# Capped attention: the division of the value bank on VectorE, the second power behind two additions, the choice of experts in pieces

### What is the reference?

```python
q, k = _head_rmsnorm(q, q_gamma), _head_rmsnorm(k, k_gamma)   # x / |x| * (gamma + 1) * 8
sim = jnp.einsum('bhid,bhjd->bhij', q, k)
sim = jnp.tanh(sim / 50.0) * 50.0
attn = jax.nn.softmax(sim * 64 ** (-0.5), axis=-1)
out = jnp.einsum('bhij,bhjd->bhid', attn, v)
...
s = sigmoid(x @ router_w.T) + bias          # 16 experts in 4 groups
gidx = top_k(group_score, 2)[1]             # group score: sum of its two largest s
topk_idx = top_k(masked, 4)[1]              # s of the chosen groups, -1 elsewhere
tw = 2.5 * tw / tw.sum(-1)                  # tw: scores of the chosen four
```

### Which lines change?

The copy of the values to `heads` and GpSimd's multiplication go; VectorE takes the reciprocals to `rec` and then multiplies them by the value bank in PSUM itself, and TensorE waits for that multiplication by the count of emptied banks. GpSimd's second power of a pass moves behind the additions of slots 2 and 3. The comparison of all experts and their ranks are cut in four pieces each, which run in passes 1 to 8 (counted from 0) behind the pair sum of slot 4; the weights follow in pass 9. Ahead of the first pass ScalarE writes the upper parts of the first queries and keys in place of VectorE.

```diff
-    def compare(x, n):
+    def compare(x, n, rows):
         beats = above[:, 0:NT * n * n].rearrange("p (t i j) -> p t i j", i=n, j=n)
-        for i in range(n):
+        for i in rows:
             if i > 0:
                 v.tensor_tensor(beats[:, :, i, 0:i], x[:, :, 0:i], x[:, :, i:i + 1].broadcast_to([P, NT, i]),
...
-    def ranks(n):
+    def ranks(n, tiles):
         beats = above[:, 0:NT * n * n].rearrange("p (t i j) -> p t i j", i=n, j=n)
-        chain.link(v.tensor_reduce(rank[:, 0:NT * n].rearrange("p (t i) -> p t i", i=n), beats, AX.X, ALU.add))
+        chain.link(v.tensor_reduce(rank[:, 0:NT * n].rearrange("p (t i) -> p t i", i=n)[:, tiles, :],
+                                   beats[:, tiles, :, :], AX.X, ALU.add))
...
-        compare(gscore[:, :, :], GROUPS)
-        ranks(GROUPS)
+        compare(gscore[:, :, :], GROUPS, range(GROUPS))
+        ranks(GROUPS, slice(0, NT))
...
-    elif part == "compared":
-        compare(masked[:, :, :], E)
-    elif part == "ranks":
-        ranks(E)
+    elif part in range(4):
+        compare(masked[:, :, :], E, range(E // 4 * part, E // 4 * (part + 1)))
+    elif part in range(4, 8):
+        ranks(E, slice(NT // 4 * (part - 4), NT // 4 * (part - 3)))
...
-        heads = sb("heads", [P, QW])
...
                 if kp == 0 and g * UNITS + i // KP > 1:
-                    pe.wait_ge(heads_done, unit(g, i // KP) - 1)
+                    pe.wait_ge(pp_out, use(g, i, 3) + 1 if i // KP % 2 == 1 else use(g, i, 0) - 3)
...
-            def project_out(n, u, g, v):
+            def project_out(n, u, divided, g, v):
                 bank(n)
-                pe.wait_ge(ot_ready, unit(g, v) + 1)
+                pe.wait_ge(pp_out, divided + 1)
...
-                        project_out(use(g, i, 7), 7, g, 2 * half)
...
-                        project_out(use(g, i, 13), 13, g, 2 * half + 1)
...
-            project_out(use(PAIRS, 0, 1), 1, PAIRS, 0)
+            project_out(use(PAIRS, 0, 1), 1, use(PAIRS, 0, 0), PAIRS, 0)
...
+
+            def first_heads(i):
+                for j, x in enumerate((1, 0)):
+                    act.wait_ge(pp_ps, START + 7 + 2 * i + j)
+                    nc.scalar.activation((Q_hi, K_hi)[x][:, i * CH:(i + 1) * CH], psP[:, j, :], ACT.Copy,
+                                         scale=fac[:, x:x + 1]).then_inc(upper_done, 1)
+
+            act.wait_ge(factor_done, START + 2)
+            first_heads(0)
             for g in range(0, PAIRS):
                 for i in range(SLOTS):
+                    if (g, i) == (0, 1):
+                        first_heads(1)
...
-            def divide(reciprocal, projected):
-                pool.wait_ge(pp_out, reciprocal + 1)
-                pool.wait_ge(pp_ps, projected)
-                nc.gpsimd.tensor_tensor(OT[:, :], heads[:, :], rec[:, :], ALU.mult).then_inc(ot_ready, 1)
-
             def add_keys(g, i):
 
                 pool.wait_ge(pair_done, START + g * SLOTS + i + 1)
...
                 nc.gpsimd.tensor_tensor(a, a, pairs[:, i % 2, :, :], ALU.add).then_inc(sum_done, 1)
...
                     squares(use(g, i, 2), b, 0, groups)
                     norms(0, groups)
-                    divide(use(g, i, 3), use(g, i, 0) - 1)
                     add_keys(g, i + 1)
                     squares(use(g, i, 5), b, 1, groups + 1)
                     normed(b, 0, groups, use(g, i, 0) - 1)
-                    norms(1, groups + 1)
                     add_keys(g, i + 2)
                     add_keys(g, i + 3)
+                    norms(1, groups + 1)
                     normed(b, 1, groups + 1, use(g, i, 0) - 1)
                     add_keys(g, i + 5)
-                    divide(use(g, i, 10), use(g, i, 8))
                     add_keys(g, i + 6)
                     add_keys(g, i + 7)
-            divide(use(PAIRS, 0, 0), use(PAIRS, 0, 0) - 1)
...
-                v.tensor_scalar((Q_hi, K_hi)[x][:, cols], psP[:, u % 2, :], fac[:, x:x + 1], None, ALU.mult)\
-                    .then_inc(upper_done, 1)
                 uppers[0] += 1
+                if uppers[0] > 4:
+                    v.tensor_scalar((Q_hi, K_hi)[x][:, cols], psP[:, u % 2, :], fac[:, x:x + 1], None, ALU.mult)\
+                        .then_inc(upper_done, 1)
                 dve.wait_ge(upper_done, START + uppers[0])
                 v.scalar_tensor_tensor(out=(Q_lo, K_lo)[x][:, cols], in0=psP[:, u % 2, :], scalar=fac[:, x:x + 1],
                                        in1=(Q_hi, K_hi)[x][:, cols], op0=ALU.mult, op1=ALU.subtract).then_inc(pp_out, 1)
...
-            def unit_out(g, n):
-                dve.wait_ge(pv_ps, START + g * SLOTS + KP * (n + 1))
-                dve.wait_ge(ot_ready, unit(g, n) + 1)
-                v.tensor_copy(heads[:, :], psO[:, n % 2, :]).then_inc(heads_done, 1)
...
-            def reciprocals(n, u, g, l):
+            def divide(n, u, g, l):
                 dve.wait_ge(pp_ps, n + 1)
-                dve.wait_ge(ot_ready, unit(g, l))
-                v.reciprocal(rec[:, :], psP[:, u % 2, :]).then_inc(pp_out, 1)
+                if (g, l) == (0, 0):
+                    v.tensor_scalar(OT[:, :], psP[:, u % 2, :], 0.0, None, ALU.mult).then_inc(pp_out, 1)
+                else:
+                    v.reciprocal(rec[:, :], psP[:, u % 2, :]).then_inc(rec_done, 1)
+                    dve.wait_ge(rec_done, unit(g, l))
+                    dve.wait_ge(pv_ps, START + g * SLOTS + KP * l)
+                    v.tensor_tensor(OT[:, :], psO[:, (l + 1) % 2, :], rec[:, :], ALU.mult).then_inc(pp_out, 1)
...
-            routing(nc, m, dve, chain, "compared")
...
-                    if (g, half) != (0, 0):
-                        unit_out(g - 1 + half, 3 - 2 * half)
                     queries_keys(use(g, i, 2), 2, b, 2)
                     norms(0, groups)
                     add_pair(g, i + 1)
-                    reciprocals(use(g, i, 3), 3, g, 2 * half)
-                    if (g, half) == (0, 0):
-                        routing(nc, m, dve, chain, "ranks")
+                    divide(use(g, i, 3), 3, g, 2 * half)
...
-                    unit_out(g, 2 * half)
-                    if (g, half) == (0, 0):
+                    if 0 < 2 * g + half < 9:
+                        routing(nc, m, dve, chain, 2 * g + half - 1)
+                    elif 2 * g + half == 9:
                         routing(nc, m, dve, chain, "weights")
                     heads_out(use(g, i, 9), 9, b, 0, 0)
                     add_pair(g, i + 5)
-                    reciprocals(use(g, i, 10), 10, g, 2 * half + 1)
+                    divide(use(g, i, 10), 10, g, 2 * half + 1)
                     heads_out(use(g, i, 11), 11, b, 1, 1)
                     add_pair(g, i + 6)
...
-            unit_out(PAIRS - 1, 3)
-            reciprocals(use(PAIRS, 0, 0), 0, PAIRS, 0)
+            divide(use(PAIRS, 0, 0), 0, PAIRS, 0)
             add_out(use(PAIRS, 0, 1), 1, 0)
```

More of the change, by code:

```diff
@@ L1592, in capped_attention @@
         psP = ps("psP", [P, 2, BANK])
[L1593 to L1596, removed]
+        names = ("s_ps tanh_done exp_done pv_ps pair_done sum_done rec_done pp_ps pp_out sq_done "
+                 "red_done ss_done rn_done hat_done upper_done factor_done cleared rchain").split()
+        (s_ps, tanh_done, exp_done, pv_ps, pair_done, sum_done, rec_done, pp_ps, pp_out, sq_done,
+         red_done, ss_done, rn_done, hat_done, upper_done, factor_done, cleared, rchain) = sems = [sem(name) for name in names]
         g_in, w_in, wo_in = m.g_in, m.w_in, m.c_wo_in
@@ L1685, in key_sums @@
                 if (g, v) == (0, 0):
-                    pe.wait_ge(cleared, START + 2)
+                    pe.wait_ge(cleared, START + 1)
                 for e in range(2):
@@ L1744, in _ @@
                     elif p == 3:
-                        project_out(use(g, i, 7), 7, g, 2 * half)
+                        project_out(use(g, i, 7), 7, use(g, i, 3), g, 2 * half)
                     elif p == 5:
@@ L1748, in _ @@
                     elif p == 7:
-                        project_out(use(g, i, 13), 13, g, 2 * half + 1)
+                        project_out(use(g, i, 13), 13, use(g, i, 10), g, 2 * half + 1)
             key_sums(use(PAIRS, 0, 0), 0, PAIRS, 0)
-            project_out(use(PAIRS, 0, 1), 1, PAIRS, 0)
+            project_out(use(PAIRS, 0, 1), 1, use(PAIRS, 0, 0), PAIRS, 0)
         @block.scalar
@@ L1810, in _ @@
             nc.gpsimd.memset(acc[:, 1, :, :], 1.0).then_inc(cleared, 1)
-            nc.gpsimd.memset(heads[:, :], 0.0).then_inc(cleared, 1)
             for i in range(2):
@@ L1815, in _ @@
                 normed(0, i, START + i, START)
-            pool.wait_ge(cleared, START + 2)
+            pool.wait_ge(cleared, START + 1)
             for g in range(0, PAIRS):
```

### What does the profiler show before the change?

One profiled execution on the slowest core, in us unless ns is written; L12 is line 12 of the kernel. 1 busy time (PEld: TensorE's weight loads), 2 busy tenths in 40 slices (PEclk: granted clock), 3 DMA queues, 4 the chain that ended last, 5 costly groups with the idle time before them and its releaser, 6 DMA issues. The chain is left out here.

```text
span 3432.9 us, 94495 instructions
## 1 busy us (share of the span) xinstructions
PE 3050.9 (89%) x40200; PEld 2045.7 (60%) x40200; DVE 2542.3 (74%) x3530; ACT 2005.9 (58%) x3082; POOL 2438.9 (71%) x1631
## 2 busy tenths in 40 slices
PE   7999998878889899988988898999769999999899
PEld 3444444457767677776776676777544444544487
DVE  5666666657787787777778777777578888787777
ACT  4555555536666666566666666665446676666522
POOL 5444444469999998899899899988357777777600
PEclk9999999989999999999999999999989999999899
DMA  1000000013223222322322322222100000000001
GB/s 63 6 6 6 6 6 6 6 51 84 64 64 96 60 57 69 90 61 63 87 64 64 88 60 63 70 61 61 42 8 4 4 4 4 4 4 4 1 22 29
DMA packets 88960, 138.35 MB, mean 40 GB/s; under 512 B 19808, under 2 KB 36064, under 8 KB 87776
## 3 DMA queue, kind: packets, MB, share of 16 engines
q1 hardware_dynamic: 88544, 132.31, 14.3%
HBM read 30.53 MB, written 1.05 MB: 9 GB/s over the span
## 5 line engine op out<-in xcount | busy, mean ns | idle before, releaser
L1311 POOL TENSOR_TENSOR b_rn<-b_ss,minus_half 128x16 f32<-128x16 f32 x192 | 562.0, 2927 | 6.1
L510 POOL TENSOR_TENSOR a_prob<-a_prob,a_scale 128x1024 f32<-128x1024 f32 (+1 forms) x192 | 278.5, 1468 | 388.1 <-DVE a_scale L577 206.3
L1299 POOL TENSOR_TENSOR b_t<-b_t 128x1024 f32<-128x1024 f32 x192 | 456.7, 2378 | 126.6 <-DVE b_t L1152 124.6
L1316 POOL TENSOR_TENSOR b_hat<-b_t,b_rn 128x1024 f32<-128x1024 f32 x192 | 365.6, 1904 | 13.7
L1768 ACT ACTIVATE c_prob<-c_psS 128x2048 f32<-128x2048 f32 x128 | 239.8, 1873 | 226.0 <-DVE c_pairs L1887 111.3
L1808 POOL TENSOR_TENSOR c_acc<-c_acc,c_pairs 128x1024 f32<-128x1024 f32 x96 | 246.9, 2572 | 61.2 <-DVE c_pairs L1887 58.9
L446 ACT ACTIVATE a_prob<-a_psS,a_nmax 128x512 f32<-128x512 f32 (+3 forms) x384 | 219.8, 581 | 114.2 <-DVE a_nmax L551 113.0
L829 PE MATMUL b_psC<-ident,b_hat 128*128 128x128 f32 x1536 | 229.6, 280 | 57.5 <-ACT b_hid L1057 23.1
L551 DVE TENSOR_REDUCE a_nmax<-a_psS 128x2 f32<-128x1024 f32 (+1 forms) x193 | 183.0, 948 | 105.6 <-PE a_psS L319 82.6
L1648 PE MATMUL c_psO<-c_prob,c_V 128*64 128x512 f32 x1024 | 249.7, 609 | 0.5 <-ACT c_prob L1771 0.5
L1771 ACT ACTIVATE c_prob<-c_prob 128x2048 f32<-128x2048 f32 x128 | 244.9, 1914 | 4.1
(11 more groups left out here) (258 smaller groups left out, 8080.3 us busy)
## 6 DMA issues: line engine op xcount, KB each, us to landing
b_win<-b_v SPq DMA_DIRECT2D x576, 128.0 KB
b_win<-b_v SPq DMA_DIRECT2D x384, 64.0 KB
b_w_raw<-in_b_wqkv SPq DMA_DIRECT2D x5, 1536.0 KB, 7.9
b_wo<-in_b_wo SPq DMA_DIRECT2D x6, 512.0 KB, 3.4
e_w_gu<-in_e_gate_up SPq DMA_DIRECT2D x18, 128.0 KB, 2.0
b_w<-in_b_w SPq DMA_DIRECT2D x6, 341.0 KB, 3.3
a_wb<-in_a_wqkv SPq DMA_DIRECT2D x9, 192.0 KB, 2.3
a_wa<-in_a_wqkv SPq DMA_DIRECT2D x9, 192.0 KB, 2.4
```

Of the source, the lines that this page charges most:

```text
L510: nc.gpsimd.tensor_tensor(prob[:, i % 4, :, c * CH:c * CH + n], prob[:, i % 4, :, c * CH:c * CH + n], spread(scale[:, i % 2, c, :], 2, n), ...
L1299: nc.gpsimd.tensor_tensor(t1[:, x, :], t1[:, x, :], t2[:, x, :], ALU.add).then_inc(pchain, 1)
L1311: nc.gpsimd.tensor_tensor(rn[:, x, :], ss[:, x, :], m.minus_half[:, 0:H], ALU.pow).then_inc(pchain, 1)
L1316: nc.gpsimd.tensor_tensor(hat[:, u, 1 - x, :].rearrange("p (hp e f) -> p e hp f", e=2, f=DH), t1[:, x, :].rearrange("p (e hp f) -> p e hp ...
```

### How long did it take before?

| | us |
|---|---|
| time, median of 3 | 3426.27 (3424.15 to 3428.97) |
| time of the profiled execution | 3434.7 |
| its span in the trace | 3432.9 |
| granted TensorE clock, mean share of full speed | 0.978 |
| busy: PE, DVE, POOL, ACT | 3050.9, 2542.3, 2438.9, 2005.9 |

### What was expected?

TensorE, busy nearly without a gap in the capped attention, was taken as the bound; 1.9 us in 16 passes (30), 4 for the start and about 1 for the end sum to 35, taken as 32: 3394 us, range 3382 to 3411.

### What happened to the run time?

New time over old: 0.9914, so faster.

| | before | changed |
|---|---|---|
| time, median | 3425.21 us (3419.49 to 3428.97) | 3399.22 us (3389.28 to 3401.48) |
| ratio to before, 95% interval | | 0.9914 (0.9892 to 0.9936) |
| span of the profiled execution | 3432.9 us | 3387.1 us |
| capped attention in the trace, first copy of `c_qk` to last addition to `x` | 736.1 us | 705.2 us |
| one pass of eight slots without a piece of the choice of experts | 42.96 us | 41.25 us |

The kernel became 26 us faster.

What follows compares the result with a forecast made beforehand.

Steps and rivals of the forecast that it cites:

- The place of the wait: Capped attention, middle of each pass: TensorE's key sums idle for GpSimd's additions, 34.6 us in all, about 2.2 a pass; should close.
- ScalarE's waits for VectorE's pair sums: Capped attention: ScalarE waits for these sums, but TensorE's own order fills the waits; no size given.
- What closes it: GpSimd's additions, behind them the second power: both end up to 3.8 us sooner; two divisions of 1.285 us a pass leave too.
- The slack of the late power: Each pass: normalized heads of the second power come later, but still an estimated 2 us ahead of their transposes.
- The charge: VectorE's multiplication directly behind the reciprocal of 3.348 us frees the bank only afterwards: 0.3 us a pass lost.
- The choice of experts: Comparison held VectorE 6.5 us ahead of the first pass; in pieces, 4 us gained at the start, nothing for the rest.
- The end: End of the capped attention: the last division without GpSimd gives about 1 us.

### Why was the prediction right, and which of its steps missed?

**The cause.** The change took 26 us off 3425 (ratio 0.9914, 0.9892 to 0.9936), mainly because in the capped attention TensorE no longer waits for GpSimd's sums. The attention runs in 16 passes of eight slots; in the middle of each, ahead of the key sums (over the partitions of GpSimd's accumulators), TensorE waited 1.9 us for GpSimd's additions, and now it doesn't. A pass that holds no piece of the choice of experts fell from 42.96 to 41.25 us, which is 27 us in 16 passes, and TensorE's waits in it from 2.25 to about 0.8 us.

Two parts of the change do this, and only together. With the second power (GpSimd's power of -1/2 for the later half of the heads that a pass prepares) moved behind the two additions and nothing else, the kernel took as long as before (ratio 1.0000, 0.9987 to 1.0014). With the division (the multiplication of the values by the reciprocals) moved to VectorE, the power left in front and the choice of experts in one block, it took 0.9961 of the time (0.9948 to 0.9974). With both and the choice in one block, 0.9911 (0.9891 to 0.9931). The first of these results also holds a loss of clock: with the power alone moved, a pass at full clock took 42.43 us, 0.5 less than before, and one with the lower clock behind the wait 44.06, 1.7 of it in the eight matmuls that follow. At full clock the order thus gave 0.5 us a pass and the division 0.4, and both together 1.7.

In the two profiled executions the attention fell by 30.9 us, and the terms read from them give about 30: 27 for the passes, 7 for the start, 1 for the end, 3 for three passes of the kernel before that took 1.1 us more in or behind a lower clock, less 9 for the pieces of the choice of experts.

**The place of the wait.** The prediction read from the trace that TensorE's only large idle time was its key sums waiting for GpSimd's additions, 34.6 us in all, and said that this would close. It did: 3.3 us are left. The 2.2 us a pass that it made of them were 1.9, as one wait of 4.4 us stands behind the last pass. It also left aside ScalarE's waits for VectorE's pair sums, 111 us in the trace before, since TensorE's own work filled them. That held nearly: 68 us of them are left, and TensorE's own waits for ScalarE are 0.3 us a pass before and 0.5 after.

**What closes it.** This is the main step that missed. The prediction gave the gain to the order of the power and let the two divisions leave GpSimd "too". The order alone only moves the wait: the key sums stop waiting, but the normalized heads come late, and the transposes stand 1.94 us where the key sums had stood 1.92. GpSimd's queue has to be shorter as well for both of its results to be in time. In the changed kernel the power starts 8.9 us behind the tanh of slot 4 (counted from 0); with the order alone it was 11.6. With the division alone the key sums still waited 0.7 us a pass and the scores 0.95 us for ScalarE.

**The slack of the late power.** The prediction expected the normalized heads 2 us ahead of their transposes. They came 0.14 us ahead of their start, and the transposes had waited 0.31 us. The estimate went by the starts in the trace before; in the changed kernel the second addition waits 1.24 us for a pair sum that itself was held up, and the normalization takes 2.38 us in place of 1.9.

**The charge.** 0.3 us a pass was charged for the bank that comes free only behind the multiplication. The slot concerned grew by 0.06 us (5.61 to 5.67); the multiplication takes 0.69 us, beside an addition of GpSimd as without one. The new cost lies elsewhere: an operation of VectorE on 16 columns takes 2.42 us beside an addition of GpSimd, and the slot in which it falls grew by 0.4 us (6.17 to 6.57). That the sum came out near all the same, 1.9 us a pass forecast and 1.7 measured, is in part luck: the wait was sized too large, and the charge named the wrong slot.

The Trainium skill, page "SBUF — State Buffer", section "SBUF: two separate sides", calls the port pair that VectorE and GpSimd share "an exclusive lock, not a bandwidth split", held for a whole instruction by whichever begins first, where VectorE's operation has two inputs in SBUF or is in a mode that uses both ports. The trace agrees for the addition: the operation that takes 0.17 us alone ended 0.02 us behind the addition that ran beside it. It does not agree for the power: a pair sum, with two inputs in SBUF, that began 0.3 us behind the power took 1.22 us, as it does alone, and here the measurement decides.

**The choice of experts.** The prediction counted 4 us for the start and nothing for the pieces. By the trace the time up to the end of pass 0 fell by 8.9 us, 1.7 of which every pass gains, and passes 1 to 10 took 9.1 us more than ten passes without a piece. Both terms were too small, and that they cancel is luck: with the comparison, ranks and weights put back in one block the ratio was 0.9911 and the capped attention 2 us shorter. What ScalarE's first heads are worth in the start was not tried by itself.

**The end.** 1 us was forecast for the last division without GpSimd; from the last tanh to the last addition to the output the time fell from 20.7 to 19.6 us. Only 0.6 us of that stand behind the start of the last reciprocals (7.57 to 6.96 us), where the division is; the last key sums, ahead of them, wait 3.3 us in place of 4.4. With the division on VectorE and the power left in front, the whole stretch took 21.3 us.

### What carries over to other kernels?

When one engine's queue feeds two consumers in order, putting one result first can merely move the wait, as it did here, unless the queue also gets shorter: try order and removal separately and together, since here 0 us and 13 us became 30 (with the choice of experts in one block). A small operation of VectorE placed beside a long one of GpSimd is costed by what it may have to wait out, not by its own length. Work cut up to fill gaps is free only if the gaps are on the engine that takes it and nothing on the path stands behind it.

### What did the runs show of the hardware?

GpSimd's addition (128x1024) holds up VectorE's operations of some kinds that lie in SBUF alone: 16 columns took 2.42 us against 0.17, a comparison of 64 columns 2.38 us against 0.23. Which of the two began first made the difference: begun 0.01 to 0.05 us ahead of the addition, the 16 columns took 0.17 us. VectorE's operations that read a bank of PSUM were not held up: beside an addition as without one, the copies took 0.68 to 0.69 us, the multiplication 0.69 and the reciprocals 3.35. Nor was the sum over 128x1024 in SBUF, 1.21 us beside the normalization and with no GpSimd instruction running.

GpSimd's power held up no pair sum that began behind it: with the power alone moved, pair sums that began 0.3 us behind the power took 1.22 us, as they do with no GpSimd instruction running. A pair sum that has begun ahead of the power holds up the power: in all six traces the power took 3.81 to 3.91 us then, and 2.90 to 2.92 us where VectorE read a PSUM bank at its start. So some 0.9 us of the 3.82 that the change moves are not the power's own.

The granted clock fell behind idle times of TensorE of only 1.9 to 2.3 us, in some passes and not in others: with the power alone moved, the eight value matmuls behind a wait of 1.94 us took 3.62 us in place of 1.94, and the 4 us stretch that holds them has a mean granted clock of 0.62 of full speed, so part of it at the lower of the two levels (1.2 GHz of 2.4). That made a pass of 42.43 us one of 44.06. In the kernel before, passes 10, 11 and 14 took 1.1 us more than the rest, in or right behind stretches with a mean granted clock of 0.96; in eleven passes of the changed kernel, where TensorE's waits are mostly under 0.5 us, it was 1.00.
